# Two graph layers on one core: another engine passes on "rows are there", the last graph stage runs one block ahead, gathers are shared out anew, and a control table becomes 16 bits wide

### What does this kernel compute?

```python
# layer 0
msgs = xw[edge_src] * edge_weight[:, None]
z = jax.ops.segment_sum(msgs, edge_dst, num_segments=12500)
# layer 1
gcn_out = segment_sum(norm[:, None] * h[src], dst) + b_gcn          # h = x @ W_gcn
e = leaky_relu(al_src[src] + al_dst[dst], 0.2)
ee = jnp.exp(e - segment_max(e, dst)[dst])
att = ee / segment_sum(ee, dst)[dst]
gat = segment_sum(att[..., None] * hg[src], dst).reshape(n, H * DH) + b_gat   # hg = x @ W_gat
out = gcn_out + gat @ W_proj + b_proj
out = bn_gamma * (out - bn_mean) * rsqrt(bn_var + 1e-5) + bn_beta
return relu(out) + x
```

### What was edited?

GpSimd instead of SyncE passes on that a lot of rows has landed, between the 98 gathers of `node_tops` that it issued in one go before. In `finish_gnn` VectorE's `divide` and ScalarE's `scale_sums` are put one block ahead of the rest. 42 instead of 28 lots are gathered during `context1`. Layer 0's control table is written and read as 16-bit unsigned numbers, and the wait takes the number as it is.

```diff
@@ item_tables
-                dve.tensor_scalar(ctl[:, :, 0], ctl[:, :, 0], 8, None, ALU.logical_shift_left).then_inc(code_ready, 1)
+                dve.tensor_scalar(ctl[:, :, 0], ctl[:, :, 0], 8, None, ALU.logical_shift_left).then_inc(step, 1)
+                dve.wait_ge(step, n.up())
+                dve.tensor_copy(ctl_short[:, :, :], ctl[:, :, :]).then_inc(code_ready, 1)
@@ aggregate0
-        ctl = ph.sb("ctl", [1, 2, LOT_ROWS * 2], I32)
+        ctl = ph.sb("ctl", [1, 2, LOT_ROWS * 2], U16)
...
-                                pe.wait_ge(free, need & 127)
+                                pe.wait_ge(free, need)
@@ row lots
-CTX_LOTS = 28
+CTX_LOTS = 42
@@ sum_sets, GpSimd
-                for b in range(NODE_BLOCKS):
-                    pool.indirect_dma_start(g.node_tops[:, b, :], None, g.tops, bass.IndirectOffsetOnAxis(g.last_edge[:, b:b + 1], 0)).then_inc(picked, 16)
+                for lot in range(ROW_LOTS):
+                    pool.wait_ge(loaded[lot % SUM_SLOTS], 16 * (lot // SUM_SLOTS + 1))
+                    pool.sem_inc(rows_ready, 1)
+                    if lot % 2 == 0:
+                        b = lot // 2
+                        pool.indirect_dma_start(g.node_tops[:, b, :], None, g.tops, bass.IndirectOffsetOnAxis(g.last_edge[:, b:b + 1], 0)).then_inc(picked, 16)
@@ sum_sets, SyncE
-                def relay(lot):
-                    sp.wait_ge(loaded[lot % SUM_SLOTS], 16 * (lot // SUM_SLOTS + 1))
-                    sp.sem_inc(rows_ready, 1)
-
...
-                    if lot >= RELAY:
-                        relay(lot - RELAY)
-                for lot in range(ROW_LOTS - RELAY, ROW_LOTS):
-                    relay(lot)
@@ finish_gnn, ScalarE (scale_sums and keep_turned hold the instructions that body held)
+                scale_sums(0, 0, 0, True)
+
+                def body(k, first, last):
                     for u in range(UNROLL):
...
+                        b, w = UNROLL * k + u, u % 2
+                        early = first and u < 2
+                        if not (last and u == UNROLL - 1):
+                            scale_sums(b + 1, 1 - w, (u + 1) % LOADS, first and u == 0)
+                        keep_turned(b, w, early)
+                        keep_gat(b, w, early)
+                peeled_both(act, STEPS, body)
@@ finish_gnn, VectorE (own_part holds the end of the old divide)
+                divide(0, 0, 0, 1, Count(0), True)
+
+                def body(k, first, last):
                     for u in range(UNROLL):
...
+                        b, w, s = UNROLL * k + u, u % 2, u % LOADS
+                        if not (last and u == UNROLL - 1):
+                            divide(b + 1, (u + 1) % LOADS, 1 - w, 2 * k + (u + 1) // LOADS + 1, Count(5 * b + 5), first and u == 0)
+                        own_part(b, s, w)
                         if not (first and u == 0):
-                            add(b - 1, (u - 1) % UNROLL, None)
-                peeled(dve, STEPS, body)
-                add(NB - 1, UNROLL - 1, None)
+                            add(b - 1, (u - 1) % LOADS, 1 - w)
+                peeled_both(dve, STEPS, body)
+                add(NB - 1, (UNROLL - 1) % LOADS, 1)
```

More of the change, by code:

```diff
@@ L69 @@
 ROW_LOTS = -(-EDGE_TILES // LOT_TILES)
+assert ROW_LOTS == 2 * NODE_BLOCKS
 LOT_SLOTS = 4
@@ L340, in item_tables @@
         ctl = ph.sb("ctl", [P, ITEM_GROUPS, 2], I32)
+        ctl_short = ph.sb("ctl_short", [P, ITEM_GROUPS, 2], U16)
         code_ready, code_moved = ph.sem("code_ready"), ph.sem("code_moved")
@@ L359, in _ @@
                     act.dma_start(g.code_row.rearrange("(g p) -> p g", p=P), code[:, :]).then_inc(code_moved, 16)
-                    act.dma_start(g.ctl_row.rearrange("(g p) c -> p g c", p=P), ctl[:, :, :]).then_inc(code_moved, 16)
+                    act.dma_start(g.ctl_row.rearrange("(g p) c -> p g c", p=P), ctl_short[:, :, :]).then_inc(code_moved, 16)
                 act.wait_ge(code_moved, 32)
@@ L2447, in sum_sets @@
     SET_STEP = 20
-    RELAY = SUM_SLOTS - 1
     WIDTH = LOT_TILES * XROW
@@ L2662, in keep_gat @@
                     act.activation(gt[:, w, :, :], ps_g[:, :, :], ACT.Copy).then_inc(gat_kept, 1)
-                def body(k, first):
-                    for u in range(UNROLL):
[L2666 to L2687, removed]
+                def scale_sums(b, w, s, early):
+                    act.wait_ge(scaled, b + 1)
+                    if not early:
+                        act.wait_ge(turned, b - 1)
+                    for h in range(H):
+                        op = act.activation(u_[:, w, h, :], z[:, s, h, 0:C], ACT.Copy, scale=den[:, w, 1, h:h + 1])
+                    op.then_inc(mixed_in, 1)
@@ new lines, in keep_turned @@
+                def keep_turned(b, w, early):
+                    act.wait_ge(turned, b + 1)
+                    if not early:
+                        act.wait_ge(out_done, b - 1)
+                    for c in range(KC):
+                        op = act.activation(ut[:, w, c, :, :], ps_t[c][:, 0:WEIGHTS * P].rearrange("p (w n) -> p w n", w=WEIGHTS), ACT.Copy)
+                    op.then_inc(kept, 1)
+                scale_sums(0, 0, 0, True)
+                def body(k, first, last):
+                    for u in range(UNROLL):
+                        b, w = UNROLL * k + u, u % 2
[4 more added lines that the diff above has]
+                        keep_gat(b, w, early)
@@ L2776, in _, with divide @@
                 dve.wait_ge(exp_out, 1)
-                def divide(b, u, count, n, early):
-                    s, w = u % LOADS, u % 2
+                def divide(b, s, w, count, n, early):
                     dve.wait_ge(loaded[s], 48 * count)
@@ L2798, in divide, with own_part @@
                     dve.tensor_scalar(u_[:, w, H, :], u_[:, w, H, :], col(g.dinv, b), None, ALU.mult)
+                def own_part(b, s, w):
                     dve.wait_ge(mixed_in, b + 1)
@@ L2802, in divide, with add @@
                     op.then_inc(mixed_done, 1)
-                def add(b, u, n):
-                    s, w = u % LOADS, u % 2
+                def add(b, s, w):
                     dve.wait_ge(out_done, b + 1)
                     dve.scalar_tensor_tensor(x_block(g, b), ps_o[w][:, :], 0.0, xx[:, s, :], ALU.max, ALU.add).then_inc(added, 1)
-                def body(k, first):
+                divide(0, 0, 0, 1, Count(0), True)
+                def body(k, first, last):
                     for u in range(UNROLL):
-                        b = UNROLL * k + u
-                        divide(b, u, 2 * k + u // LOADS + 1, Count(5 * b), first and u < 2)
+                        b, w, s = UNROLL * k + u, u % 2, u % LOADS
+                        if not (last and u == UNROLL - 1):
+                            divide(b + 1, (u + 1) % LOADS, 1 - w, 2 * k + (u + 1) // LOADS + 1, Count(5 * b + 5), first and u == 0)
+                        own_part(b, s, w)
                         if not (first and u == 0):
-                            add(b - 1, (u - 1) % UNROLL, None)
-                peeled(dve, STEPS, body)
-                add(NB - 1, UNROLL - 1, None)
+                            add(b - 1, (u - 1) % LOADS, 1 - w)
+                peeled_both(dve, STEPS, body)
+                add(NB - 1, (UNROLL - 1) % LOADS, 1)
 def select(nc, g):
@@ L3080, in build @@
     g.code_row = dram("code_row", [ITEM_COLS], I32)
-    g.ctl_row = dram("ctl_row", [ITEM_COLS, 2], I32)
+    g.ctl_row = dram("ctl_row", [ITEM_COLS, 2], U16)
     g.h_rows = dram("h_rows", [PAD_NODES, ROW])
```

### What does the profiler show before the change?

How to read it: one execution, slowest core, us unless ns; L and a number is a source line. 1 busy time by engine, 2 the same in 40 slices (tenths; PEclk the granted TensorE clock), 3 DMA queues, 4 the chain that set the end, 5 groups by cost and what they waited for, 6 DMA issues and landing times. The chain is left out here.

```text
span 10857.2 us, 131006 instructions
## 1 busy us (share of the span) xinstructions
PE 7626.3 (70%) x29983; PEld 5432.9 (50%) x29984; DVE 3484.2 (32%) x7879; ACT 2008.0 (18%) x4530; POOL 3723.0 (34%) x3908
## 2 busy tenths in 40 slices
PE   3788766777789676777777546666666655556898
PEld 3555544444667453555555423433433344445787
DVE  3111232233422433444444542223222233334100
ACT  1134200000112121122222100011122223331221
POOL 1577777777000064677777440000000000002000
PEclk9988788888789768888888767777777778885999
DMA  5777788888310265677777523333333332221001
GB/s 158 231 233 228 257 310 317 311 315 307 119 35 21 58 198 159 218 236 239 235 238 237 163 94 115 112 109 114 114 112 110 112 105 88 87 85 48 25 18 60
DMA packets 591196, 1719.66 MB, mean 158 GB/s; under 512 B 110179, under 2 KB 309688, under 8 KB 498382
## 3 DMA queue, kind: packets, MB, share of 16 engines
q1 hardware_dynamic: 327518, 997.19, 27.0%
q0 software_dynamic: 186128, 651.41, 18.8%
q10 hardware_dynamic: 77444, 69.95, 2.2%
HBM read 1100.24 MB, written 620.37 MB: 158 GB/s over the span
## 5 line engine op out<-in xcount | busy, mean ns | idle before, releaser
L2556 PE MATMUL sums_ps_sum<-x_sb,sums_weighted 128*125 x4124 | 1613.7, 538 | 838.5 <-DVE sums_weighted L2523 604.5
L689 POOL DMA_INDIRECT rows_ring<-h_rows,src_idx x1660 | 1720.0, 1036 | 670.1 <-issue 505.4
L1791 POOL DMA_INDIRECT x_sb<-xn_rows,src_tile x1563 | 1521.6, 973 | 614.7 <-issue 446.6
L2556 PEld LDWEIGHTS sums_ps_sum<-x_sb,sums_weighted 128*125 128x125 f32 x4124 | 957.5, 256 | 1494.6 <-issue 1389.2
L770 PE MATMUL agg_ps_sum<-agg_rows,agg_sel_w 128*128 128x257 f32 x3320 | 1146.9, 491 | 474.5 <-issue 385.2
L2523 DVE SCALAR_TENSOR_TENSOR sums_weighted<-x_sb 128x125 f32 x2062 | 719.7, 349 | 1718.4 <-SPq L2495 1057.2
L549 POOL TENSOR_TENSOR x_sb<-x_sb,norm_xn 128x512 f32 (+1 forms) x50 | 63.9, 1278 | 3437.0 <-DVE norm_xn L531 3437.0
L770 PEld LDWEIGHTS agg_ps_sum<-agg_rows,agg_sel_w 128*128 128x128 f32 x3320 | 600.0, 226 | 769.5 <-issue 644.7
L745 DVE TENSOR_TENSOR agg_sel<-iota,dst_item 128x1280 bf16<-128x1280 f32 x166 | 248.5, 1497 | 1097.1 <-PE agg_ps_sum L771 1094.6
L2586 ACT ACTIVATE sums_z<-sums_ps_sum 125x257 f32<-125x257 f32 x500 | 192.5, 385 | 2049.2 <-PE sums_ps_sum L2556 2044.3
L2714 PE MATMUL fin_ps_g<-fin_ut,fin_wgat 128*64 128x128 f32 x1568 | 188.0, 412 | 417.1 <-ACT fin_ut L2680 417.1
(11 more groups left out here) (534 smaller groups left out, 11065.5 us busy)
## 6 DMA issues: line engine op xcount, KB each, us to landing
edge_rows<-rows_ring POOLq DMA_DIRECT2D x166, 1290.0 KB
agg_rows<-edge_rows SPq DMA_DIRECT2D x166, 1290.0 KB
row_lots<-x_sb SPq DMA_DIRECT2D x195, 1048.0 KB
x_sb<-row_lots SPq DMA_DIRECT2D x195, 1048.0 KB
sums<-sums_z ACTq DMA_DIRECT2D x500, 125.5 KB
fin_z<-sums SPq DMA_DIRECT2D x97, 642.5 KB, 3.8
xn_turned<-norm_xt SPq DMA_DIRECT2D x200, 256.0 KB, 2.0
rows_ring<-h_rows,src_idx POOLq DMA_INDIRECT x1660
```

Source lines behind the costliest of these rows:

```text
L689: pool.indirect_dma_start(self.ring[:, s, i, :], None, self.table, bass.IndirectOffsetOnAxis(g.src_idx[:, item:item + 1], 0)).then_inc(sel ...
L1791: pool.indirect_dma_start(self.ring[:, s, i, :], None, g.xn_rows, bass.IndirectOffsetOnAxis(g.src_tile[:, tile:tile + 1], 0)).then_inc(sel ...
L2556: pe.matmul(ps[0:M, bass.ds(bank, SW)], weighted[:, s + j, :, :].rearrange("p n w -> p (n w)"), rows[:, bass.ds(off, SW)], start=False, st ...
```

### How long did it take before?

| what | value |
|---|---|
| time, median of 3 | 10842.56 us |
| the profiled execution, time / span | 10859.08 / 10857.2 us |
| granted TensorE clock, mean | 0.82 |
| TensorE, VectorE, ScalarE, GpSimd busy | 70%, 32%, 18%, 34% |
| layer 0's aggregation, first to last matmul | 1239.4 to 2854.3 us |
| `context1`, first to last exponential | 3959.8 to 4387.3 us |
| `mix1`, first to last query bias | 4426.1 to 6102.1 us |
| `mix1`: TensorE idle before L2044 for the load of `mix_xt` | 337.5 us |
| all gathers L1791: 1563, mean 973 ns, idle of GpSimd before them | 614.7 us |
| `sum_sets`, first to last matmul | 6351.5 to 8777.8 us |
| `sum_sets`: TensorE busy at L2556; idle before it, for VectorE | 1613.7; 838.5, 604.5 us |
| `sum_sets`: VectorE idle before L2523 for SyncE L2495 | 1057.2 us |
| `finish_gnn`, first to last scaling on ScalarE | 8802.0 to 9812.6 us |

### What did the forecast say?

Four stages were each given their own limit: TensorE's pace, the block cycle, the gathers, and busy DMA engines. Gains of 310, 220, 130 and 20 us sum to 680 us, giving 10160 us, range 10030 to 10310.

### Did it help?

New time over old: 0.9486, so faster.

The changed kernel takes 10260.26 us (median of 3 runs, 10252.52 to 10356.59) against 10842.56 us: the ratio is 0.9486, 95% interval 0.94 to 0.9573. The profiled execution took 10260.26 us, its span 10258.4 us, 598.8 us less than the span before.

What follows compares the result with a forecast made beforehand.

Steps and rivals of the forecast that it cites:

- Segment sums: Segment-sums stage, 206 half-turns: VectorE runs ahead, TensorE sets the pace at 10.1 us per half; gain 310 us.
- End of the graph layer: Graph layer's end, 98 blocks: heads and ScalarE leave the cycle, 10.27 us per block becomes 8.0; gain 220 us.
- Gathers: Mixer, paced by gathers: fourteen lots move to the context stage, saving 145 us, some 15 come back; gain 130 us.
- Layer 0's aggregation: Layer 0's aggregation, DMA engines 90% busy while gathering: one register operation less per item gains perhaps 20 us.

### Why was the prediction right on the whole, and where it failed?

The forecast was 10160 us, 10030 to 10310, by a gain of 680 us; 10260.26 us and 582 us were measured (599 us between the two profiles). The main cause of the gain is the order of waits in the segment sums, 297 us of it: SyncE had passed on that a lot's rows were there only after waiting for the use of an older lot, so that VectorE came to a stop at nearly each lot (193 waits for that signal, 1057.2 us), and TensorE after it. Three of the four forecast terms came out within 13 us; the fourth, small one had the wrong sign.

- **Segment sums: 310 us forecast, 297 measured.** The step was that VectorE would run ahead and TensorE would set the pace, and it held: in the changed kernel's trace, at each half-turn of ten items, the first product was ready before TensorE's own load of registers ended. With the signal given by SyncE itself, but ahead of that wait, the stage took 2121.8 us, and with GpSimd 2128.9 us, against 2426.3 before: the place of the signal among the waits counts, not the engine that gives it. The Trainium skill (DMA: Bandwidth & Descriptors, "Anatomy of one DMA — SWDGE (gpsimd) path") says that DMA engines don't wait on semaphores and that a wait takes place on the issuing sequencer before dispatch. The runs agree for SyncE's loads here: its wait ahead of a load held up the signal that stood behind it, and putting the signal first took VectorE's idle time for it from 1057.2 to 388.2 us. That the size came out so near is in part luck. A half-turn takes 10.3 us, not 10.1: the gap for register loads was taken as 2.6 us, and TensorE's idle time is (2128.9 - 1496.7)/206 = 3.1 us, about 95 us more over the stage; the matmuls were taken as 7.5 us, and are 1496.7/206 = 7.3, about 50 us less. And 206 x 10.1 us leaves a gain of 346 us, not "about 330"; the 36 us that the forecast stayed below that, for leftover waits, covered most of what the gaps cost more.
- **End of the graph layer: 220 us forecast, 207 measured.** The step was that add, divide, own part, transposes and projection stay in the chain and that the heads and ScalarE fall out. With the old order put back alone that stage took 1004.4 us, with the new one 800.9. Divided by 98, as in the forecast, a block takes 8.17 us instead of 8.0: from the first transpose to the addition it is 4.7 us on the mean, over 4.8 in 65 of 98 blocks and under 4.0 in the others, where 4.0 and part of 0.3 for handovers were allowed.
- **Gathers: 130 us forecast, 141 measured.** The step was that the mixer is paced by the gathers: with 28 lots in the context stage again, GpSimd's gathers took 2187.7 us instead of 2048.5, and the kernel 10396.18 us. Taken off were 15 us for the context stage; it grew by 3 us.
- **Layer 0's aggregation: 20 us of gain forecast, 46 us lost.** This is the step that failed: "its DMA engines 90% busy while gathering; one register operation less per item is worth perhaps 20 us". It went wrong twice. First, a DMA share of 90% wasn't the limit. TensorE never caught up with the gathers: with 32 bits and the mask the stores of 69 of the 166 lots had been issued by 1300 us and TensorE had worked through 5, and at the last gather it still had 21 lots to go (27 with 16 bits, 38 with 16 bits and the mask). The last gathers of these three kernels started at 2689.4, 2684.5 and 2670.2 us, so they hardly moved, while the stage took 1610, 1661 and 1766 us; it follows TensorE's own instruction queue. With 32 bits and the mask 465 of TensorE's 472 us of idle time stand right behind a load of registers, with 16 bits and the mask 580 of 588. There, with 16 bits, the mask was worth 105 us, not 20: with the mask the stage took 1766.3 us, without it 1661.3. Second, the width of the numbers was given no price at all. With 32 bits and mask the stage took 1609.9 us, with 16 bits and mask 1766.3 us, TensorE's instructions being otherwise the same: 156 us. (These stages are of one profile each; by the medians of whole kernels the mask cost 86 us and the width 135.) A load of ten 16-bit numbers took 2.38 us or more each time; of the loads of ten 32-bit numbers, after the last gather, half took 1.07 us and half 2.41 us, so that a lot of two loads paid about 1.3 us more. The Trainium skill (DMA: Bandwidth & Descriptors, "Latency and other measured facts") gives a floor of about 600 ns for such a load. TensorE's loads from the control table agree with that as a floor, all being over 1.07 us, but what they cost here is two to four times as much.

Without the table's change the kernel took 10211.51 us; the other three parts give 631 us of the forecast 660.

What stays open: why one 32-bit load of a lot is fast and the other not, and why no 16-bit load is. The trace fixes which one: the first of each lot (1.08 us on the median) and never the second (2.41 us at least). The table of the segment sums, of 32 bits too, shows the same turn about, with at least 1.07 and 2.41 us. Each 32-bit load begins 40 bytes after the one before, and the loops run through them in pairs, so that the place in the table and the place in the loop change together; no run parts the two. That the loads of the segment sums' table got longer (2.11 us on the mean before, 2.41 after) because TensorE and VectorE now load at the same time was not tried either. A kernel with 32 bits and no mask wasn't run, so what the mask costs with 32 bits isn't known.

### What carries over to other kernels?

When one engine does both "wait until a buffer is free" and "tell others that a buffer is full", put the telling ahead of the waiting, or on another engine; here this alone was worth about 300 us. A high DMA share (here 90%) doesn't by itself make a stage DMA-bound: look into the queue of the engine that would have to be waiting, for an instruction that shows as "issue" or under another engine's name, here a load of registers. And a change of a type in a table that an engine's queue reads is a change of instruction with a price of its own, to be timed apart from what it allows to leave out.

### What did the runs show of the hardware?

- TensorE's load of ten numbers into registers from layer 0's control table took 2.38 us or more with 16-bit numbers. With 32-bit ones the first load of each lot took 1.07 us or more (median 1.08) and the second 2.41 us or more. Single loads took up to 7.3 us while the gathers ran and the DMA engines were 87 to 89% busy.
- One operation on a register in TensorE's queue, 32 ns long, cost 63 ns per item of the stage's time with 16-bit numbers (105 us for 1660 items; 86 us by the medians of the whole kernel).
- Such loads leave no busy time on TensorE, and the idle time that they cause stands as "issue" or under VectorE's name: a load of 3.83 us accounts for a gap of 4.07 us that the profile puts down to VectorE.
